# Slot rows gathered during the attention, weight units pre-rounded, projection and LN2 rearranged

**Profiler page.** The page is one execution under the profiler, slowest core; times in us unless marked ns, Lnnn a source line. Parts: engine busy times, 40 slices in busy tenths (PEclk is TensorE's granted clock), DMA queues, the critical chain, the costliest instruction groups (busy, mean ns, idle before and its releaser), DMA issues.

```text
span 2273.5 us, 34226 instructions; the slowest of 8 cores (2184.3 to 2273.5 us)
## 1 busy us (share of the span) xinstructions
PE 1788.8 (79%) x13931; PEld 1095.6 (48%) x13933; DVE 951.3 (42%) x1797; ACT 698.2 (31%) x1355; POOL 232.1 (10%) x373
## 2 busy tenths in 40 slices
PE   1567999999888888667999999999876566676623
PEld 0233444445555554236455545455555466666523
DVE  2546734446777544664223333333343520312223
ACT  1331000001222424554044544545664602021201
POOL 0000000000000110001000000000001011111364
PEclk9789999999999999899999999999989699999866
DMA  8554425226565358889031210300219399999951
GB/s 181 169 156 158 116 47 121 56 56 137 130 134 127 64 112 186 184 178 186 1 75 19 47 20 10 57 10 10 57 31 189 53 171 170 170 180 180 206 135 62
DMA packets 77209, 247.24 MB, mean 109 GB/s; under 512 B 10158, under 2 KB 18350, under 8 KB 73842
## 3 DMA queue, kind: packets, MB, share of 16 engines
q0 software_dynamic: 47520, 166.51, 41.4%
q1 hardware_dynamic: 29524, 78.44, 11.3%
HBM read 378.58 MB, written 22.02 MB: 176 GB/s over the span
## 4 chain that ended last, share of the span: by engine, by line
PE 29%; DMA 19%; DVE 6%; issue 5%; ACT 4%; POOL 1%; SPq 0%; DVEq 0%; ACTq 0%; POOLq 0%
DMA b_ring<-wu 13%; PE ps L1502 10%; PE ps L1498 9%; PE ps L1884 3%; DMA b_xp<-x_all 3%; DMA b_xr<-xs_rows 2%; PE ps L1554 1%; PE ps L874 1%; DVE b_fk L1697 1%; PE ps L1557 1%; PE ps L1577 1%; PE ps L1579 1%; ACT b_xn L1367 1%; DMA b_sv<-s_rows,b_si 1%; DVE b_ta L1841 1%
## 5 line engine op out<-in xcount | busy, mean ns | idle before, releaser
L592 PE MATMUL ps<-b_ring,b_xn 128*128 128x512 bf16 x1664 | 392.6, 397 | 5.3 <-DVE b_kl L659 5.3
L1972 POOL DMA_DIRECT2D b_ring<-wu x289 | 153.4, 538 | 1959.9 <-PE ps L592 498.1
L1654 ACT ACTIVATE b_pb<-ps 128x384 bf16<-128x384 f32 x464 | 219.8, 487 | 274.7 <-PE ps L1557 274.3
L874 PE MATMUL ps<-b_xn,b_ring 128*128 128x256 bf16 (+1 forms) x1536 | 266.8, 329 | 1.5 <-DVE b_v L674 1.5
L592 PEld LDWEIGHTS ps<-b_ring,b_xn 128*128 128x128 bf16 x1664 | 167.5, 102 | 208.0 <-issue 38.6
L1502 PE MATMUL ps<-b_ring,b_xn 128*128 128x512 bf16 x1024 | 249.8, 379 | 19.6 <-DVE b_vg L1723 13.3
L1498 PE MATMUL ps<-b_xn,b_ring 128*128 128x512 bf16 x1024 | 258.1, 379 | 6.2 <-DVE b_fk L1697 4.5
L1884 PE MATMUL ps<-b_h,b_ring 128*128 128x0 bf16 x2048 | 148.2, 232 | 92.8 <-issue 48.9
L1939 DVE TENSOR_TENSOR b_x<-ps,b_x 128x384 f32<-128x384 f32 x128 | 70.9, 557 | 340.1 <-PE ps L1884 285.5
L1884 PE MATMUL ps<-b_x2n,b_ring 128*128 128x0 bf16 x2048 | 144.0, 230 | 75.8 <-DMA b_ring<-wu 49.1
L874 PEld LDWEIGHTS ps<-b_xn,b_ring 128*128 128x128 bf16 x1536 | 150.2, 99 | 94.1 <-issue 2.7
(11 more groups left out here) (204 smaller groups left out, 2192.7 us busy)
## 6 DMA issues: line engine op xcount, KB each, us to landing
b_ring<-wu POOLq DMA_DIRECT2D x289, 512.0 KB
b_xb<-x_all SPq DMA_DIRECT2D x22, 1024.0 KB, 6.6
b_tab<-tabf SPq DMA_DIRECT2D x16, 768.0 KB, 5.8
b_tk<-tabk SPq DMA_DIRECT2D x40, 256.0 KB, 3.7
b_xp<-x_all SPq DMA_DIRECT2D x24, 256.0 KB, 7.5
out_own<-b_yo SPq DMA_DIRECT2D x24, 256.0 KB, 6.5
xn_rows<-b_xt SPq DMA_DIRECT2D x6, 512.0 KB, 4.0
xs_rows<-b_xs SPq DMA_DIRECT2D x4, 768.0 KB, 10.4
```

The source lines that it names most:

```text
L592: i = pe.matmul(b.ps[n % 4][:], b.xn[:, ct, t * P:(t + 1) * P], w[:, (ct % 4) * 512:(ct % 4) * 512 + 512], start=(ct == 0), stop=(ct == CT ...
L874: i = pe.matmul(ps[:, 0:cw], wt[:, ct * P:(ct + 1) * P], b.xn[:, ct, r.L * P + c0:r.L * P + c0 + cw], start=(ct == 0), stop=(ct == CT - 1))
L1654: act.activation(b.pb[ti % 6][:, 0:cw], b.ps[2 + ti % 2][:, 0:cw], AF.Exp).then_inc(s["ex"], c.up("ex", ti))
L1972: pool.dma_start(out=b.ring[slot][:], in_=d["wu"][src]).then_inc(s[w], c.up(w, key, 16))
```

**Starting point.**

| | before |
|---|---|
| time, median of 3 runs (lowest to highest) | 2294.86 us (2272.9 to 2440.36) |
| profiled execution, and its span | 2275.31 us, 2273.5 us |
| spans of the ten-tile cores (0, 2, 4, 6) | 2232.4, 2210.7, 2184.3, 2185.0 us |
| spans of the six-tile cores (1, 3, 5, 7) | 2270.6, 2273.5, 2239.9, 2250.3 us |
| busy on core 3 | PE 1788.8 us (79%), DVE 951.3 us (42%), ACT 698.2 us (31%), POOL 232.1 us (10%) |
| DMA on core 3 | 247.24 MB, mean 109 GB/s |

**Computes.**

```python
xn = layernorm(x)                       # x: 4 x 2048 x 2048, f32
s = retention(xn) @ w_proj              # qkv, xpos, decay mask, group norm, silu gate
d = argmax(xn @ w_router.T)             # one of three branches per token
out0 = xn + simple_bias
out1 = xn + xn @ w_down.T @ w_up.T
out2 = transformer_layer(xn)            # LN1, 16 heads, causal, wo, LN2, gelu FFN 8192
g = silu(where(d == 0, out0, where(d == 1, out1, out2)))
return x + s * g
```

**Modification.** Rows of x and s are gathered into slot order during the attention (`pool_row`), written to HBM by SyncE (`sp_s4`) and loaded at the end in plain blocks (`sp_s7`) into buffers of their own for each group of columns; only the scatter of the output stays with GpSimd after the last unit, and the transposes back are spread over the last feed-forward units. On six-tile cores 80 of the 128 feed-forward units (five of each eight) are rounded from HBM to HBM in earlier stages ("cast") and later loaded as bf16. In s3 the normed row block is added on TensorE with an identity instead of being loaded and added by DVE; the norms for LN1 are reordered, and some move into Q. LN2 works on pairs of rows, every third of them on GpSimd. In s0, loads are put in another order, the statistics run two tiles ahead, and ten-tile cores get four `xt` buffers instead of two.

```diff
+        self.NX = 2 if left else 4
...
+        self.rows = [(k, st) for st in range(self.OT) for k in ("x0", "s", "x1")]
+        u = self.umap[("FK", 2)]
+        for i, x in enumerate(self.rows):
+            ex.setdefault(u + i // 2, []).append(("row",) + x)
+        self.early = [U_F1 + u for u in range(128) if u % 8 < 5] if L else []
+        room = []
+        if L:
+            for p in range(1, 4):
+                room += [(("RKT", p, 3), 5), (("RV", p, 3), 3)]
+            room += [(("Q", h), 1) for h in range(0, H, 2)] + [(("G", ct), 1) for ct in range(0, CT, 2)]
+            room += [(("FK", h), 4) for h in (4, 5, 6, 8, 9, 10, 12, 13, 14, 15)]
+        i = 0
+        for key, n in room:
+            for _ in range(n):
+                ex.setdefault(self.umap[key] + 1, []).append(("cast", i))
+                i += 1
+        assert i == len(self.early)
         self.extra = ex
+        GS = 4 * self.NR
+        self.back = {}
+        for g in range(3):
+            for j in range(1, GS):
+                a, e = (j - 1) * self.OT // (GS - 1), j * self.OT // (GS - 1)
+                i = (g + 1) * GS + j
+                self.back[(i // self.NR, i % self.NR)] = [(g, st) for st in range(a, e)]
...
-                    pe.wait_ge(s["z"], c.at("z", n - 2))
+                    pe.wait_ge(s["gl"], c.at("gl", n - 2))
                 pe.matmul(b.ps[3 + n % 2][:], b.lrm[:, t * P:(t + 1) * P],
-                          b.wup[:, p * 512:(p + 1) * 512], start=True,
-                          stop=True).then_inc(s["u"], c.up("u", n))
+                          b.wup[:, p * 512:(p + 1) * 512], start=True, stop=False,
+                          skip_group_check=True)
+                col = (r.L + t) * P
+                for j in range(4):
+                    i = pe.matmul(b.ps[3 + n % 2][:, j * P:(j + 1) * P], b.xn[:, p * 4 + j, col:col + P],
+                                  eye, start=False, stop=(j == 3), skip_group_check=True)
+                i.then_inc(s["u"], c.up("u", n))
...
-            dve.wait_ge(s["u"], c.at("u", n))
-            dve.wait_ge(s["xl%d" % x], c.at("xl%d" % x, n))
-            if n >= 2:
-                dve.wait_ge(s["gl"], c.at("gl", n - 2))
-            dve.tensor_tensor(b.z[n % 2][:], b.ps[3 + n % 2][:], b.xnp[x][:],
-                              op=ALU.add).then_inc(s["z"], c.up("z", n))
-            while k < len(todo) * (n + 1) // N:
+            while k < self.norm_due(n):
                 self.dve_norm(dve, k, todo[k])
                 k += 1
             dve.wait_ge(s["scp"], c.at("scp", n))
@@ -1333,6 +1395,7 @@
             dve.tensor_tensor(b.sx[:], b.so[x][:], b.g[n % 2][:], op=ALU.mult
                               ).then_inc(s["sgd"], c.up("sgd", n))
             dve.wait_ge(s["sgd"], c.at("sgd", n))
+            dve.wait_ge(s["xl%d" % x], c.at("xl%d" % x, n))
...
+    def norm_due(self, n):
+        r = self.r
+        each = 4 * len(r.all_ch)
+        p, t = divmod(n, r.OT)
+        if p == 0:
+            return CT * (t + 1) // r.OT
+        if p < 4:
+            return CT + (p - 1) * each + each * (t + 1) // r.OT
+        return CT + 3 * each + min(each, (n - 4 * r.OT + 2) // 2)
...
-            sp.dma_start(out=b.xnp[x][:], in_=d["xn_rows"][t * P:(t + 1) * P, p * 512:(p + 1) * 512]
-                         ).then_inc(s["xl%d" % x], c.up("xl%d" % x, ("n", n), 16))
...
-                dve.tensor_tensor(ta, b.x2[:, ct, c0:c0 + cw], ms, op=ALU.subtract
+            for ct in range(0, CT, 2):
+                n = (k * CT + ct) // 2
+                if self.on_pool(n):
+                    continue
+                u = self.turn(n)
+                ta, tb = b.ta[u % 2][:, :, 0:cw], b.tb[u % 2][:, :, 0:cw]
+                dve.tensor_tensor(ta, b.x2[:, ct:ct + 2, c0:c0 + cw],
+                                  ms.unsqueeze(1).broadcast_to([P, 2, cw]), op=ALU.subtract
                                   ).then_inc(s["dve"], c.up("dve", ("tA", n)))
                 dve.wait_ge(s["dve"], c.at("dve", ("tA", n)))
-                if n >= 2:
-                    dve.wait_ge(s["n2"], c.at("n2", n - 2))
-                dve.tensor_tensor(tb, ta, rv, op=ALU.mult).then_inc(s["tb"], c.up("tb", n))
+                if u >= 2:
+                    before = [q for q in range(n) if not self.on_pool(q)][-2]
+                    dve.wait_ge(s["n2"], c.at("n2", 2 * before + 1))
+                dve.tensor_tensor(tb, ta, rv.unsqueeze(1).broadcast_to([P, 2, cw]), op=ALU.mult
+                                  ).then_inc(s["tb"], c.up("tb", n))
...
+    def sp_s4(self, sp):
+        r, b, d, s, c = self.r, self.b, self.d, self.s, self.c
+        for i, (k, st) in enumerate(r.rows):
+            sp.wait_ge(s["gr" + k[0]], c.at("gr" + k[0], i))
+            if k == "s":
+                sp.dma_start(out=d["s_slot"][st * P:(st + 1) * P, :], in_=b.sts[:]
+                             ).then_inc(s["gws"], c.up("gws", i, 16))
+            else:
+                c0 = int(k[1]) * 1024
+                sp.dma_start(out=d["x_slot"][st * P:(st + 1) * P, c0:c0 + 1024], in_=b.stx[:]
+                             ).then_inc(s["gwx"], c.up("gwx", i, 16))
+    def on_pool(self, n):
+        return n % 3 == 2
+    def turn(self, n):
+        return sum(not self.on_pool(q) for q in range(n))
+    def pool_s5(self, pool):
+        r, b, s, c = self.r, self.b, self.s, self.c
+        last = None
+        pool.wait_ge(s["mo"], c.at("mo", CT * r.NR - 1))
+        for k in range(r.NR):
+            _, _, c0, cw = r.ranges[k]
+            pool.wait_ge(s["v2"], c.at("v2", k))
+            for ct in range(0, CT, 2):
+                n = (k * CT + ct) // 2
+                if not self.on_pool(n):
+                    continue
+                tp, tq = b.tp[:, :, 0:cw], b.tq[:, :, 0:cw]
+                if last is not None:
+                    pool.wait_ge(s["tq"], c.at("tq", last))
+                pool.tensor_tensor(tp, b.x2[:, ct:ct + 2, c0:c0 + cw],
+                                   b.ms[:, c0:c0 + cw].unsqueeze(1).broadcast_to([P, 2, cw]),
+                                   op=ALU.subtract).then_inc(s["tp2"], c.up("tp2", n))
+                pool.wait_ge(s["tp2"], c.at("tp2", n))
+                if last is not None:
+                    pool.wait_ge(s["n2"], c.at("n2", 2 * last + 1))
+                pool.tensor_tensor(tq, tp, b.rv[:, c0:c0 + cw].unsqueeze(1).broadcast_to([P, 2, cw]),
+                                   op=ALU.mult).then_inc(s["tq"], c.up("tq", n))
+                last = n
...
-            if x[0] == "F2" and x[1] == 3 and k == r.NR - 1 and x[2] % 4 == 0 and x[2]:
-                self.pe_back(pe, x[2] // 4 - 1, eye)
-        self.pe_back(pe, 3, eye)
-    def pe_back(self, pe, g, eye):
-        r, b, s, c = self.r, self.b, self.s, self.c
+            if x[0] == "F2" and x[1] == 3:
+                for g, st in r.back.get(x[2:], []):
+                    self.pe_back(pe, g, st, eye)
         for st in range(r.OT):
-            n = g * r.OT + st
-            pe.wait_ge(s["sl7"], c.at("sl7", (g * 4 + 3, r.range_of[st])))
-            if n >= 2:
-                pe.wait_ge(s["yb"], c.at("yb", n - 2))
-            for q in range(4):
-                i = pe.transpose(self.bf(6 + n % 2)[:, q * P:(q + 1) * P],
-                                 b.sgb[:, q, st * P:(st + 1) * P], eye)
-            i.then_inc(s["tb7"], c.up("tb7", n))
+            self.pe_back(pe, 3, st, eye)
...
+    def sp_s7(self, sp):
+        r, b, d, s, c = self.r, self.b, self.d, self.s, self.c
+        xrow = d["x_slot"].rearrange("(t p) c -> p t c", p=P)
+        srow = d["s_slot"].rearrange("(t p) c -> p t c", p=P)
+        sp.wait_ge(s["f1"], c.at("f1", (63, r.NR - 1)))
+        for k in ("x", "s"):
+            last = [i for i, x in enumerate(r.rows) if x[0][0] == k][-1]
+            sp.wait_ge(s["gw" + k], c.at("gw" + k, last))
+        for g in range(4):
+            if g:
+                sp.wait_ge(s["sl7"], c.at("sl7", (g * 4 - 1, r.NR - 1)))
+            for k, (t0, nt, _, _) in enumerate(r.ranges):
+                if g:
+                    sp.wait_ge(s["lx%d" % k], c.at("lx%d" % k, g - 1))
+                sp.dma_start(out=b.xo[g][:, t0:t0 + nt, :], in_=xrow[:, t0:t0 + nt, g * 512:(g + 1) * 512]
+                             ).then_inc(s["lx%d" % k], c.up("lx%d" % k, g, 16))
+            for k, (t0, nt, _, _) in enumerate(r.ranges):
+                if g:
+                    sp.wait_ge(s["yb"], c.at("yb", (g - 1) * r.OT + t0 + nt - 1))
+                sp.dma_start(out=b.sv[:, t0:t0 + nt, :], in_=srow[:, t0:t0 + nt, g * 512:(g + 1) * 512]
+                             ).then_inc(s["ls%d" % k], c.up("ls%d" % k, g, 16))
...
-            if u == r.umap[("F2", 3, 10)]:
-                self.pool_fetch(pool, 0)
+            if u == 4:
+                pool.wait_ge(s["xn"], c.at("xn", 4))
+            if u == r.umap[("F1", 8)]:
+                self.pool_s5(pool)
             if slot in last:
                 f = last[slot]
```

(163 more changed lines are left out.)

77 lines of the change are left out of this document (48 added, 29 removed).

**After the run.** Change in run time: -6.3%.

| | before | after |
|---|---|---|
| time, median (lowest to highest) | 2367.61 us (2272.9 to 2456.53), 4 runs | 2139.77 us (2135.04 to 2143.14), 4 runs |
| ratio after / before | | 0.9368, 95% interval 0.9284 to 0.9451 |
| profiled core, its span | core 3 (six tiles), 2273.5 us | core 0 (ten tiles), 2136.2 us |
| spans of the ten-tile cores (0, 2, 4, 6) | 2232.4, 2210.7, 2184.3, 2185.0 us | 2136.2, 2112.9, 2113.5, 2108.9 us |
| spans of the six-tile cores (1, 3, 5, 7) | 2270.6, 2273.5, 2239.9, 2250.3 us | 2095.4, 2100.6, 2089.3, 2103.6 us |

A forecast was written before the change was run, and what follows sets the result against it. The six-tile cores were taken to end the kernel, weight loads bounding core 3's feed-forward: 2273.5 - 70 (feed-forward) - 90 (end) - 35 (projection) - 25 (front and LN2), near 2054 us; predicted 2055 us, range 2000 to 2115.

The forecast's parts named there:

- the ten-tile cores come to 2016 us, so the six-tile cores still end: Core 0: feed-forward stays, the end shrinks, earlier stages and LN2 give 60 us; near 2016 us, so core 3 ends.
- feed-forward 70 us shorter: Core 3's feed-forward, bound by weight loads: five of eight units at half the bytes save 88 us, of which 70 taken.
- The floor of 18.9 us: Feed-forward on core 3: eight units at TensorE's pace of 2.36 us a unit would need 18.9 us, against 24.37.
- end 90 us shorter: Core 3's 151 us tail: with rows in slot order, six units (15 us) and a last group with stores (45 us) remain.
- projection, front and LN2 60 us together: Core 3: folding the sum into TensorE removes the `b_xp` wait, 35 us in projection; front and LN2 give 25 together.
- Projection, front and LN2 give 60 us.: Core 0: these stages together were to give 60 us more, besides the shorter end.
- The 226 us after the feed-forward shrink to 70.: Core 0's end: feed-forward taken as TensorE's own until 2006.56 us, the 226 us after it shrinking to some 70.
- LN2 gives a part.: LN2 on core 0: counted within the 60 us from projection, front and LN2, with no size of its own.
- The strongest way to slower: GpSimd's queue: 80 roundings at 3.05 us and 18 gathers at about 10 us hold the ring, 424 us; chance of slower 0.01.

**Why the prediction was off: right on direction, too low by 85 us.**

The prediction was 2055 us with a range of 2000 to 2115; the measured median is 2139.77. **The step that failed is "the ten-tile cores come to 2016 us, so the six-tile cores still end": core 0, with ten tiles, took 2136.2 us and ended the program. The main cause of the shortfall, 45 of its 85 us, is that the row gathers in the attention stand between weight loads in GpSimd's queue: the attention of core 0 grew by 50.9 us, and with the gathers alone placed elsewhere in the queue it fell to 467.1 us and the kernel took 2094.31 us, inside the range. The 6.3% gain itself has two parts that the runs separate. With the gathers and the end of before put back, the rest of the change alone brought the longest span from 2273.5 to 2188.2 us, and the new end with its slot rows brought it to 2136.2: on core 0 the time from the last F1 matmul (F1 and F2 are the two feed-forward products) to the end fell from 237.8 to 128.2 us. Of the 237.8 us, 57.6 were idle time of TensorE that the profile does not explain; with the new end it is at most 8.9 us on any core. In the rest the pre-rounding is needed: without the 80 pre-rounded units the kernel took 2179.7 us and the six-tile cores ended.** What the stages ahead of the attention won on core 0, 51.7 us, no run took apart.

- *Six-tile cores: feed-forward 70 us shorter, since five of eight units are read at half the bytes.* Right, and somewhat low. Eight units took 24.4 us before and 17.2 after, and from output projection to the last F1 core 3 won 92.8 us. The floor of 18.9 us that I set for eight units, from one unit at 2.36 us, was too high: nine units in a row took 18.97 us.
- *Six-tile cores: end 90 us shorter.* Right in kind, high in size: 63.3 us, though core 3 was rid of 46.5 us of idle time there that I had not priced (the idle time of TensorE in the last section). The chain still waits 29.1 us for the first rows of s, which I had put at nothing.
- *Six-tile cores: projection, front and LN2 60 us together.* High: 31.7 us were won up to the attention. I had put the roundings there at no cost, and they cost 39.6 us: without them core 3 starts its attention at 997.1 us instead of 1036.7, which would be 71 us won. The attention gave back 14.9 us, about one wait of 14.2 us for the value units of a group of heads; with the gathers moved it took 632.4 us, 13 less. The sum was 2054 us for core 3 and came to 2100.6.
- *Ten-tile cores: near 2016 us, so the six-tile cores still end.* This step failed, as said above. Three of its terms were wrong.
  - *Projection, front and LN2 give 60 us.* The stages ahead of the attention did give 51.7 us, but the attention took 50.9 back. I had priced GpSimd's queue only as the way to slower, as a wait per gather with everything behind it, and put it at nothing in the likeliest case. Not every held load counts: the gathers waited up to 15.0 us each, 182.1 us in all, and TensorE's matmuls of single K units (weights for the keys) never waited for a load, for which the ring of eight buffers is the likely reason. But the four value units of a group of heads are needed together and were issued over 43 us instead of in one burst of 2 us; there TensorE waited 41.1 us once, and 46.7 us in the whole attention. With the gathers moved GpSimd waited 186.8 us and TensorE 1.5.
  - *The 226 us after the feed-forward shrink to 70.* I took the end of one chain piece, 2006.56 us, for the end of the feed-forward. The last F1 matmul had started at 1994.6 us, and the 768 matmuls of the last F2 quarter come after it: at 361.79 us / 5457 = 66.3 ns each 51 us, of which some 39 us were still to come at 2006.56. From the end of the same piece the kernel now takes 127.9 us, 58 more than forecast. TensorE also stood for 18.1 us in it, since its transposes waited for DVE and DVE waited 19.3 us for the first rows of s; the two together are about the 58 us, which is a sum and not the result of a run.
  - *LN2 gives a part.* It cost: from the last matmul of the output projection to F1's long run core 0 took 68.1 us before and 75.2 after. With LN2 normed by DVE alone it took 63.7 us, and the kernel 2120.45 us.
- *The strongest way to slower: the roundings and gathers hold GpSimd's queue, 424 us.* The mechanism was the one that struck, on ten-tile cores above all, at about a tenth of that price. Of the 424 us, 180 stood for 18 gathers on a six-tile core: on core 3 they waited 125.1 us in all, of which 14.2 reached TensorE. The other 244 stood for the roundings: without them core 3 starts its output projection 35 us earlier.

Groups of the end on core 0, 2005 to 2137 us after, show what is left there (busy us, mean ns, idle before and its releasers):

```profile
L2014 PE MATMUL ps<-a_h,a_ring 128*128 128x0 bf16 x768 | 60.9, 237 | 4.9 <-issue 4.8
...
L2086 DVE TENSOR_TENSOR a_yt<-ps,a_sv 128x512 f32<-128x512 bf16 x40 | 27.3, 682 | 21.9 <-DMA a_sv<-s_slot 19.3 <-issue 1.3 <-remote 0.8
```

The F2 matmuls fill half of the 128 us. With the gathers moved the wait for the first rows of s was 20.8 us and the end took 2071.6 - 1950.9 = 120.7 us, so this part did not depend on them. Loading those rows earlier was not tried.

**What to carry to other kernels.**

When an engine both issues the loads and waits for other things, its queue is a resource of its own: ask which loads stand directly behind each wait, and whether they are needed one by one or as a group. Before a tail is priced, count the instructions of the stage in the last long piece of the chain against the number that the code has. Work moved to a second engine can slow the first one by more than it takes off it, so compare the mean of one instruction, alone and beside it. When a trace of one core is set against a trace of the same core, see first whether both have the same idle time that nothing explains.

**What the runs showed of the hardware that was not expected.**

- DVE's tensor-tensor of 128x768 f32 took 0.95 us alone and 1.75 to 2.0 us on average in the stage where GpSimd ran the same kind of operation, and single ones took up to 2.56 us, about the length of one GpSimd operation (2.46 us); in the same trace the operations with no GpSimd operation beside them took 0.95 to 0.96 us. The Trainium skill, "SBUF — State Buffer", section "Who interferes with whom", says that a DVE instruction with two SBUF inputs contends with a GpSimd instruction that reads SBUF; the trace agrees, 2.56 us against 0.95.
- The same unit of weights in the same ring costs less as bf16: eight units took 17.2 us with five of them pre-rounded and 24.4 us with none, so a pre-rounded one, read at half the bytes, is cheaper by (24.4 - 17.2) / 5 = 1.4 us, an estimate from the chain of core 3.
- With the end of before, TensorE's matmuls of the last F2 units stood idle for 38 to 67 us with no releaser that the profile shows, on the cores of one die only, and not always the same die. In the kernel before it was 45.8 to 57.6 us on cores 0 to 3 and at most 1.9 us on cores 4 to 7; with the gathers and the end of before put back in the changed kernel it was 37.6 to 66.6 us on cores 4 to 7 and at most 1.0 us on cores 0 to 3. In the four kernels with the new end it was at most 8.9 us on any core. On core 4 of the run with the old end most of it falls into 2078 to 2104 and 2126 to 2153 us, beside or just after GpSimd's gathers of rows (2075 to 2099 and 2123 to 2148 us), but core 0 of the same run made such gathers without it. What holds the matmuls is open. The row of core 0 before, then that of core 4 with the old end put back (matmuls, busy us, mean ns, idle before and its releasers):

```profile
L1884 PE MATMUL ps<-a_h,a_ring 128*128 128x0 bf16 x691 | 71.0, 261 | 59.6 <-issue 57.6 <-DVE a_x L1939 2.1
...
L2001 PE MATMUL ps<-a_h,a_ring 128*128 128x0 bf16 x600 | 63.3, 265 | 59.9 <-issue 59.8
```
